# A mixture-of-experts stage over a packed list of 71 blocks, loaded by indirect DMAs, with a contiguous row order

**Profiler page.** The page is one execution under the profiler, slowest core; times in us unless marked ns, Lnnn a source line. Parts: engine busy times, 40 slices in busy tenths (PEclk is TensorE's granted clock), DMA queues, the critical chain, the costliest instruction groups (busy, mean ns, idle before and its releaser), DMA issues. The chain is left out here.

```text
span 2856.6 us, 53922 instructions
## 1 busy us (share of the span) xinstructions
PE 2464.2 (86%) x16096; PEld 2082.2 (73%) x16096; DVE 1965.3 (69%) x4134; ACT 1112.4 (39%) x1600; POOL 1404.8 (49%) x1257
## 2 busy tenths in 40 slices
PE   3779731989969999999999999999949999999945
PEld 1222211667758999999999999999948888888944
DVE  4889976966656667666676766667627777777843
ACT  3554443357743333333333333333314333333413
POOL 1775511656653445455545545555434655555620
PEclk9888955999988999999999999999969999999965
DMA  8442936012235000000000000000012222222259
GB/s 194 116 129 68 269 75 134 0 44 73 73 111 174 18 17 15 12 16 17 17 17 17 15 13 15 15 13 14 11 40 70 68 75 77 72 62 66 76 192 293
DMA packets 201330, 199.63 MB, mean 70 GB/s; under 512 B 21214, under 2 KB 173788, under 8 KB 200192
## 3 DMA queue, kind: packets, MB, share of 16 engines
q1 hardware_dynamic: 172032, 133.12, 17.6%
q10 hardware_dynamic: 10752, 33.04, 3.8%
q0 software_dynamic: 18432, 32.34, 3.4%
HBM read 100.58 MB, written 96.99 MB: 69 GB/s over the span
## 5 line engine op out<-in xcount | busy, mean ns | idle before, releaser
L1972 POOL DMA_INDIRECT slots_x<-xg,sslot x256 | 253.4, 990 | 504.8 <-DVE sslot L1724 367.8
L1133 PE MATMUL ps<-va,pt 128*128 128x129 f32 x4096 | 498.0, 274 | 0.0
L844 ACT ACTIVATE pt<-ps 128x512 f32<-128x512 f32 x512 | 299.6, 596 | 485.0 <-PE ps L932 470.7
L1133 PEld LDWEIGHTS ps<-va,pt 128*128 128x128 f32 x4096 | 480.7, 191 | 3.5
L1996 POOL DMA_INDIRECT y_tok<-ye,ids x320 | 321.4, 1005 | 248.6 <-DVE ye L1787 157.1
L1667 DVE TENSOR_REDUCE nmax<-ps 128x1 f32<-128x1024 f32 x256 | 305.3, 1214 | 14.9 <-PE ps L1144 12.2
L1243 PE MATMUL ps<-w_sb,hm 128*128 128x128 f32 x2560 | 309.7, 281 | 0.0
L1243 PEld LDWEIGHTS ps<-w_sb,hm 128*128 128x128 f32 x2560 | 303.6, 198 | 0.1
L930 PE MATMUL ps<-qt,xt 128*128 128x256 f32 x1024 | 296.4, 289 | 1.5 <-DVE qt L1732 1.4
L932 PE MATMUL ps<-qt,xt 128*128 128x256 f32 x1024 | 289.3, 283 | 0.0
L931 PE MATMUL ps<-qt,xt 128*128 128x256 f32 x1024 | 289.1, 282 | 0.0
(11 more groups left out here) (306 smaller groups left out, 5419.1 us busy)
## 6 DMA issues: line engine op xcount, KB each, us to landing
slots_x<-p SPq DMA_DIRECT2D x80, 288.0 KB, 4.1
xe<-slots_x SPq DMA_DIRECT2D x80, 288.0 KB, 3.0
xin<-in_x SPq DMA_DIRECT2D x32, 512.0 KB, 3.3
y_tok<-zeros SPq DMA_DIRECT2D x64, 256.0 KB, 3.2
hm<-y_tok SPq DMA_DIRECT2D x32, 512.0 KB, 5.1
out<-ot ACTq DMA_DIRECT2D x32, 512.0 KB, 4.0
xc<-in_x SPq DMA_DIRECT2D x48, 256.0 KB, 5.6
res<-xc SPq DMA_DIRECT2D x32, 256.0 KB, 6.9
```

The lines of the kernel that those rows point to most:

```text
L844: nc.scalar.activation(pt[:, qq % 2, 2 * kp:2 * kp + 2, :], ps[:, 4 + kp % 2, :].rearrange("p (k n) -> p k n", k=2), ACT.Exp).then_inc(exp ...
L1133: ins = mm(ps[:, 6 + q % 2, 0:C + 1], pt[:, q // 2 % 2, k, q % 2 * P:(q % 2 + 1) * P], va[:, k, :], start=(k == 0), stop=(k == TILES - 1))
L1972: g.indirect_dma_start(slots_x, bass.IndirectOffsetOnAxis(sslot[:, k:k + 1], 0), xg[:, k, :], None, bounds_check=SLOTS - 1, oob_is_err=Fal ...
```

**Starting point.**

| | before |
|---|---|
| time, median of 3 runs | 2851.85 us (2851.11 to 2855.9) |
| time of the profiled execution | 2858.38 us |
| its span | 2856.6 us |
| TensorE busy | 2464.2 us (86%) |
| VectorE busy | 1965.3 us (69%) |
| GpSimd busy | 1404.8 us (49%) |
| ScalarE busy | 1112.4 us (39%) |
| bytes moved by DMA | 199.63 MB in 201330 packets |

**Computes.**

```python
def _L1_ffn_ref(h, gate_w, gate_b, w1, b1, w2, b2):    # B 32, L 1024, D 128, F 512, E 8
    T = B * L
    C = max(1, math.ceil(CAPACITY_FACTOR * T / E))     # 1.25 * 32768 / 8 = 5120
    x = h.reshape(T, D)
    probs = jax.nn.softmax(x @ gate_w + gate_b, axis=-1)
    idx = jnp.argmax(probs, axis=-1)
    prb = jnp.take_along_axis(probs, idx[:, None], axis=1)[:, 0]
    one_hot = jax.nn.one_hot(idx, E, dtype=jnp.float32)
    pos = (jnp.cumsum(one_hot, axis=0) * one_hot).sum(-1).astype(jnp.int32) - 1
    kept = pos < C
    buf = jnp.zeros((E, C, D), dtype=h.dtype).at[idx, jnp.where(kept, pos, C)].set(x, mode='drop')
    hmid = jax.nn.relu(jnp.einsum('ecd,edf->ecf', buf, w1) + b1[:, None, :])
    ybuf = jnp.einsum('ecf,efd->ecd', hmid, w2) + b2[:, None, :]
    y = ybuf[idx, jnp.minimum(pos, C - 1)] * (prb * kept)[:, None]
    return jnp.nan_to_num(y.reshape(B, L, D), nan=0.0, posinf=10000.0, neginf=-10000.0)
```

**Change tried.** The list of blocks is packed: an expert has at most one block that isn't full, so 64 + 7 = 71 blocks hold every kept token. The counts of all tokens are turned, on the chip, into two rows of indices for each of the 71 blocks (`where`): which 512 slots to read and whose weights. GpSimd casts an index into `here` and issues an indirect DMA with it, one for the tokens of a block and one for its weights. The weights, both biases and both matrices, lie in one row of 1,156 values for each partition, and are loaded, split (`w1p`) and copied (`w2`) for each block; a block beyond the last reads 512 extra slots of zeros. All four ReLUs of a block are on ScalarE. Both loads of block n+4 are issued in GpSimd's step for block n, ahead of its scatter. In `slots_x`, `y_tok` and the tokens' numbers, a partition now has adjacent rows in place of rows 128 apart, so a piece of a block is 2,304 bytes long where it was 576, a piece of an image of `y_tok` 4,096 where it was 512, and the zero fills have such long pieces too.

```diff
@@ -28,12 +28,13 @@
 TILES = HW // P
 FF, E = 512, 8
 FT = FF // P
-FA, FV = FT - 1, 1
 CAP = -(-5 * B * HW // (4 * E))
 BLOCK = 512
 BLOCKS = CAP // BLOCK
 BT = BLOCK // P
 SLOTS = E * CAP
+USED = B * HW // BLOCK + E - 1
+W_ROW = 2 * FF + FT + C
 ROW = C + 16
 WARM = 6
 LN_EPS = 1e-5
@@ -161,10 +162,11 @@
     d["wqkv"] = np.concatenate([W_q.T, W_k.T, W_v, np.tile(W_v[0:1], (P, 1))], 1)
     d["gate_w"] = gate_w
     d["gate_b"] = np.tile(gate_b[None, :], (P, TILES))
-    d["w1"] = w1
-    d["b1"] = b1.reshape(E, FT, P).transpose(2, 0, 1).reshape(P, E * FT)
-    d["w2"] = w2.reshape(E, FT, P, C)
-    d["b2"] = np.tile(b2.reshape(1, E * C), (P, 1))
+    d["w_rows"] = np.concatenate([w1, b1.reshape(E, FT, P).transpose(0, 2, 1),
+                                  w2.reshape(E, FT, P, C).transpose(0, 2, 1, 3).reshape(E, P, FT * C),
+                                  np.tile(b2.reshape(E, 1, C), (1, P, 1))], 2).reshape(E * P, W_ROW)
+    d["blocks"] = np.concatenate([np.tile(np.arange(USED)[None, :], (P, 1)), np.tile(np.arange(BLOCKS)[None, :] * BLOCK, (P, 1)),
+                                  np.arange(P)[:, None]], 1)
     eye = np.eye(P, dtype=np.float32)
     same = np.tile(np.eye(DS, dtype=np.float32), (G, G))
@@ -178,7 +180,7 @@
-    slots_x = nc.dram_tensor("slots_x", (SLOTS, ROW), F32, kind="Internal").ap()
+    slots_x = nc.dram_tensor("slots_x", (SLOTS + BLOCK, ROW), F32, kind="Internal").ap()
...
@@ -372,13 +377,13 @@
         exp_scope = ExitStack()
         es = lambda n, s, dt=F32: sb(n, s, dt, exp_scope)
-        w1 = es("w1_sb", [P, 2, FF])
+        es("where_kept", [P, USED, 2], I32)
+        es("here_kept", [P, 2, 2], I32)
+        wr = es("wr", [P, 2, W_ROW])
         w1p = es("w1p", [P, 2, 2, FF], F32R)
-        w2 = es("w2_sb", [P, 2, FT, C])
-        b1 = es("b1_sb", [P, E * FT])
-        b2 = es("b2_sb", [P, E * C])
+        w2 = es("w2_sb", [P, 2, FF + C])
         xe = es("xe", [P, 2, BT, ROW])
-        meta = es("meta", [P, E * BLOCKS * BT, 2])
+        meta = es("meta", [P, USED * BT, 2])
         ids = es("ids", [P, 2, BT], I32)
         xet = es("xet", [P, 2, 2, BLOCK], F32R)
         hm = es("hm", [P, 2, FT, BLOCK])
...
@@ -550,8 +556,8 @@
             with sp.Fori(0, BG - 1) as i:
                 sp.wait_ge(x3_free, i + 1)
                 load_x3(i + 1)
-            rows = SLOTS // P
-            flat = slots_x.rearrange("(n p) c -> p n c", p=P)
+            rows = (SLOTS + BLOCK) // P
+            flat = slots_x.rearrange("(n p k) c -> n p (k c)", p=P, k=4)
             for n in range(4, 12):
                 ch0 = 64 if n < 8 else 96
@@ -568,7 +574,7 @@
                     sp.wait_ge(zero_set, 1)
                     with sp.Fori(0, rows // 4) as i:
-                        sp.dma_start(flat[:, bass.ts(i, 4), :], blank[:, :].rearrange("p (n c) -> p n c", n=4)).then_inc(zero_st, 16)
+                        sp.dma_start(flat[bass.ds(i, 1), :, :].rearrange("n p w -> p (n w)"), blank[:, :]).then_inc(zero_st, 16)
                     sp.wait_ge(mr_ready, 1)
                     sp.dma_start(mlp1[:, :], d["mlp1"]).then_inc(mlp1_ld, 16)
                 if 5 <= n <= 8:
@@ -593,58 +599,21 @@
             sp.wait_ge(k_free, 1 + B)
             for tile, name in ((wqkv, "wqkv"), (gw[:, :], "gate_w"), (gb[:, :], "gate_b"), (rank[:, :], "rank"),
-                               (first[:, :], "first")):
+                               (first[:, :], "first"), (numbers[:, :], "blocks")):
                 sp.dma_start(tile, d[name]).then_inc(aw_ld, 16)
             sp.wait_ge(zeros_set, 1)
-            y_rows = y_tok.rearrange("(n k p) c -> n p k c", k=4, p=P)
+            y_rows = y_tok.rearrange("(n p k) c -> n p (k c)", k=4, p=P)
             with sp.Fori(0, B * HW // N512) as i:
-                sp.dma_start(y_rows[bass.ds(i, 1), :, :, :].rearrange("n p k c -> p (n k) c"),
-                             zeros[:, :].rearrange("p (k c) -> p k c", c=C)).then_inc(y_zero, 16)
+                sp.dma_start(y_rows[bass.ds(i, 1), :, :].rearrange("n p w -> p (n w)"), zeros[:, :]).then_inc(y_zero, 16)
             sp.wait_ge(y_zero, 16 * CHUNKS)
-            sp.wait_ge(scat_st, B * TILES * 16)
-            sp.wait_ge(route_done, 1)
-            sp.dma_start(b1[:, :], d["b1"]).then_inc(eb_ld, 16)
-            sp.dma_start(b2[:, :], d["b2"]).then_inc(eb_ld, 16)
-            x_blocks = slots_x.rearrange("(n j p) c -> n p j c", j=BT, p=P)
-            def load_block(n, s):
-                sp.dma_start(xe[:, s, :, :], x_blocks[bass.ds(n, 1), :, :, :].rearrange("n p j c -> p (n j) c")).then_inc(xe_ld[s], 16)
-            def load_weights(e, s):
-                sp.dma_start(w1[:, s, :], d["w1"][bass.ds(e, 1), :, :].rearrange("e k n -> k (e n)")).then_inc(ew_ld[s], 16)
-                sp.dma_start(w2[:, s, :, :], d["w2"][bass.ds(e, 1), :, :, :].rearrange("e f k n -> k (e f) n")).then_inc(ew_ld[s], 16)
-            def next_blocks(n0, pairs):
-                with sp.Fori(0, pairs) as i:
-                    for s in range(2):
-                        n = n0 + i * 2 + s
-                        sp.wait_ge(xe_full, n + 1)
-                        sp.wait_ge(meta_ready, n + 1)
-                        load_block(n + 2, s)
-            load_block(0, 0)
-            load_weights(0, 0)
-            load_block(1, 1)
-            load_weights(1, 1)
-            next_blocks(0, BLOCKS // 2)
-            with sp.Fori(0, E // 2 - 1) as ep:
-                for s in range(2):
-                    n0 = ep * (2 * BLOCKS) + (1 + s) * BLOCKS
-                    sp.wait_ge(d_full, n0 + 2)
-                    load_weights(ep * 2 + s + 2, s)
-                    next_blocks(n0, BLOCKS // 2)
-            next_blocks((E - 1) * BLOCKS, BLOCKS // 2 - 1)
             for s in range(2):
-                sp.wait_ge(y_st[s], 16 * BT * (E * BLOCKS // 2))
-            y_images = y_tok.rearrange("(b k p) c -> b p k c", k=TILES, p=P)
+                sp.wait_ge(y_st[s], 16 * BT * ((USED + 1 - s) // 2))
+            y_images = y_tok.rearrange("(b p k) c -> b p (k c)", k=TILES, p=P)
             def load_image(b, p):
-                sp.dma_start(yt[:, p, :].rearrange("p (k c) -> p k c", c=C),
-                             y_images[bass.ds(b, 1), :, :, :].rearrange("b p k c -> p (b k) c")).then_inc(yt_ld[p], 16)
+                sp.dma_start(yt[:, p, :], y_images[bass.ds(b, 1), :, :].rearrange("b p w -> p (b w)")).then_inc(yt_ld[p], 16)
             load_image(0, 0)
             load_image(1, 1)
...
@@ -875,42 +844,33 @@
             nc.scalar.activation(ex[:, 0, 0:1], rank[:, 0:1], ACT.Exp)
             all_turns(act, turn)
-            act.wait_ge(eb_ld, 32)
             act.sem_inc(xet_hi, 2)
-            act.sem_inc(hm_a, FA)
-            def high_weights(e_loads, s):
-                act.wait_ge(ew_ld[s], e_loads)
-                copy(w1p[:, s, 0, :], w1[:, s, :]).then_inc(w1_hi, 1)
-            def block(n, s, loads, e):
+            act.sem_inc(hm_a, FT)
+            def block(n, s, loads):
+                act.wait_ge(wr_ld[s], loads)
+                wait_at_least(act, u_full, n * FT - FT)
+                copy(w1p[:, s, 0, :], wr[:, s, 0:FF]).then_inc(w1_hi, 1)
                 act.wait_ge(xe_full, n + 1)
                 copy(xet[:, s, 0, :], bank(s)).then_inc(xet_hi, 1)
                 act.wait_ge(xe_ld[s], loads)
                 act.sem_inc(act_chain, 1)
                 copy(meta[:, bass.ds(n * BT, BT), :], xe[:, s, :, C:C + 2]).then_inc(meta_ready, 1)
-                for f in range(FA):
+                for f in range(FT):
                     act.wait_ge(u_full, n * FT + f + 1)
                     if f == 0:
                         act.wait_ge(d_full, n + 1)
                     act.sem_inc(act_chain, 1)
-                    nc.scalar.activation(hm[:, s, f, :], bank(2 + f), ACT.Relu, bias=b1[:, bass.ds(e * FT + f, 1)]).then_inc(hm_a, 1)
-            def expert(ep, we, last):
-                e = ep * 2 + we
-                with act.Fori(0, BLOCKS // 2) as i:
-                    for s in range(2):
-                        block(e * BLOCKS + i * 2 + s, s, e * (BLOCKS // 2 * 16) + i * 16 + 16, e)
-                if not last:
-                    high_weights(ep * 32 + 32 + 32 * we, 1 - we)
-            high_weights(32, 0)
-            with act.Fori(0, E // 2 - 1) as ep:
-                for we in range(2):
-                    expert(ep, we, False)
-            for we in range(2):
-                expert(E // 2 - 1, we, we == 1)
+                    nc.scalar.activation(hm[:, s, f, :], bank(2 + f), ACT.Relu, bias=wr[:, s, FF + f:FF + f + 1]).then_inc(hm_a, 1)
+                act.wait_ge(y_free, n + 1)
+                copy(w2[:, s, :], wr[:, s, FF + FT:W_ROW]).then_inc(w2_ready, 1)
+            for n in range(2):
+                block(n, n, 16)
+            with act.Fori(0, USED // 2 - 1) as i:
+                for s in range(2):
+                    block(i * 2 + 2 + s, s, i * 16 + 32)
```

(234 more changed lines are left out.)

**Effect.** The kernel now needs 7.2% more time.

| | before | after |
|---|---|---|
| time, median | 2851.49 us (4 runs) | 3055.89 us (3053.92 to 3057.01, 4 runs) |
| span of the profiled execution | 2856.6 us | 3053.5 us |
| last scatter into `slots_x` to last scatter into `y_tok` | 607.4 us | 814.1 us |
| from there to the end | 118.2 us | 112.7 us |

The ratio is 1.0718, 95% interval [1.0703, 1.0733]: slower by 7.2%. The profiled spans differ by 196.9 us, and the expert stage alone by 206.7 us. The last stage gives 5.5 us back, and the stages ahead of the experts ended 4.2 us earlier in this execution.

What follows compares the result with a forecast made beforehand. The prediction took GpSimd to bound the expert stage after the change, where TensorE had before. From 2852 us, +153 for the expert stage, -15 for the last stage and +5 for the list and first gathers gave 2995 us, range 2915 to 3085.

Steps and rivals of the forecast that it cites:

- The binding engine moves from TensorE to GpSimd: Expert stage: TensorE sets the pace before at 7.4 us a block, GpSimd after at about 10.5 us; +153 us.
- Working out the list and the first gathers: Making the block list and starting the first loads of the expert stage: about 5 us added.
- How a block's 10.5 us were made up: GpSimd's block in the expert stage: 5.2 us scatters, 2 x 1.7 gathers with casts, 1.7 VectorE on `ye`, semaphore hops of 0.2.
- An indirect DMA costs GpSimd about 1.0 us, whatever it moves: Expert stage: a scatter's 1.01 us plus some 0.3 us of issue, taken for all six issues of a block, 7.9 us.
- TensorE's clock as a second cost: Expert stage: if the half idle TensorE loses clock, the ring through the up matmuls grows and the time nears 3080 us.
- The last stage gives 15 us back: Last stage, bound by its DMAs: loads of y with 4 KB rows in place of 512-byte pieces save some 15 us.
- The strongest counter-case, that the gathers hide in GpSimd's idle time,: Expert stage: TensorE stays the limit, nine blocks fewer save 67 us, last stage 15: 2770 us; faster had chance 0.10.

**Why the prediction was right in sign and range, and what it missed.**

**The main cause.** The change took 9 of 80 blocks away from TensorE, which set the pace, and gave GpSimd two indirect DMAs, for tokens and weights, and two index copies for each block that is left. GpSimd then needed 11.1 us a block, in series, where TensorE had needed 7.4. 71 blocks at 11.1 are 788 us against 80 at 7.4, 592 us: 196 of the 204 us by which the kernel became slower. With both loads as direct DMAs on the sync queue and the rest of the 71 block stage kept, the kernel took 2752 us, some 300 us less, at 6.8 us a block. With the weights' gather alone off GpSimd it took 2894 us, at 8.8 us a block; with one index copy less 2976 us, at 10.0 us a block. The time fell as GpSimd's serial work fell, until TensorE was busy throughout. (The two kernels with direct DMAs load fixed rows, so most blocks meet another expert's weights, and each was timed once; 162 and 304 us are far more than the 11 us by which 13 executions of the kernel before lie apart.)

**The binding engine moves from TensorE to GpSimd: right.** The forecast was 10.5 us a block, 746 us in all; measured were 11.1 us. Its time, 2995 us, was 61 us too low, inside the range of 2915 to 3085. The size of the block accounts for 71 x 0.6 = 43 us of the miss, and the last stage for 10. Working out the list and the first gathers were put at 5 us: the first scatter into `y_tok` began 38.3 us after the last into `slots_x`, where it had been 29.8, so they cost 8.5.

**How a block's 10.5 us were made up: wrong, and the sum came near because two errors offset.** The forecast put VectorE's two operations on `ye` (the buffer of results that GpSimd scatters), about 1.7 us, in series between the gathers and the scatters. In the trace `ye` is freed as the weights' gather is being issued, and VectorE is done by the time GpSimd has cast the indices of the scatters, so they cost at most 0.06 us. What the forecast lacked is the gap between an index copy and the DMA that reads the index. GpSimd waits for the copy's own signal there, and the DMA starts 0.9 to 1.0 us after the copy; 0.3 us had been counted, the distance of a DMA behind a DMA. Three such gaps a block are 2.9 us in place of 0.9. From 10.5 us, VectorE's wait and the hops beyond the index cast take off 1.3, and cheaper index copies (0.21 us, 0.39 counted) 0.4; the gaps add 2.0 and the weights' gather, 1.27 us on average, 0.3, which makes 11.1. In the rows of the kernel before, 9 of 40 scatters had followed their cast with that gap, 8.6 us in all; the other gaps were hidden behind the wait for `ye`. With one copy for both indices the gap ahead of the weights' gather shrank from 0.91 to 0.32 us and the kernel took 79 us less: 0.80 us a block, 57 us, for the copy and the gap, and the rest from the weights' gather (1.27 to 1.04 us) and the index cast (0.58 to 0.50). So the gap is time on the path.

**An indirect DMA costs GpSimd about 1.0 us, whatever it moves: right but for one.** Scatters of 512 bytes a row took 1.02 us, gathers of 2,304 bytes 1.06, gathers of 4,624 bytes 1.03 to 1.08 at the start of the stage. Later these took 1.04 and 1.51 us in turn, 1.27 on average, and the longer ones are not a matter of bytes: the gathers of 2,304 bytes took 1.07 and 1.55 us in turn when they stood in that place. The section "Anatomy of one DMA — SWDGE (gpsimd) path" in the page "DMA: Bandwidth & Descriptors" of the Trainium skill calls descriptor generation small and variable; in this kernel it is neither small nor hidden, since six of them a block are 6.4 us of GpSimd's 11.1. The landing is another matter. The first weights of the stage, with ScalarE's first copy of them:

```profile
2127.90 1.08 POOL L1945 DMA_INDIRECT wr<-in_w_rows,here  x1 [0.95 <-POOLq L65]
...
2130.07 1.03 POOL L1945 DMA_INDIRECT wr<-in_w_rows,here  x1 [0.89 <-POOLq L65]
...
2132.11 0.63 ACT L641 ACTIVATE w1p<-wr 128x512 fp32r<-128x512 f32 x1 [22.04 <-DMA wr<-in_w_rows,here]
```

GpSimd was busy for 1.08 us, and ScalarE began on the data 4.2 us after the issue. That agrees with the page "Perfetto Trace Analysis" of the Trainium skill, section "DMA Instruction — SWDGE (GPSIMD)", by which the recorded end is the end of descriptor generation and not that of the data. With loads issued blocks ahead that latency stays off the path.

**TensorE's clock as a second cost: not on the path.** The granted clock was 0.87 after and 0.96 before, and an up matmul took 0.51 us where it had taken 0.40. The forecast kept this for the upper end of its range. As GpSimd got quicker and TensorE idled less, the clock rose: 0.92 in 2400 to 2600 us with one index copy, with TensorE busy for 155 of 200 us; 0.95 and 168 us with direct weights; 1.00 and all 200 us with both loads direct. GpSimd's own operations and gaps fill the 300 us of the changed kernel, with no wait for TensorE in them, so the lower clock cost nothing there.

**The last stage gives 15 us back: right in sign, three times too large.** It gave 5.5 us, and 4.6 us with the row order alone. The step assumed that loads of y in 4 KB pieces cost what the 4 KB stores cost, 35.2% of the queues in the last 132 us; they fell from 44.6% to 40.2% only. It also took all that the queues save to be time: loads and stores together took 10 us less of the queues (79.8% to 72.2%), and the stage is 5.5 us shorter. What fills the rest was not looked into. The row order alone in the old kernel was worth 8 us in all.

**The strongest counter-case, that the gathers hide in GpSimd's idle time,** was given as 2770 us. With the gathers away from GpSimd the kernel took 2752 us, which is near it by offsetting errors: the case kept 7.4 us a block, and TensorE needed 6.8, which is 43 us, while the last stage gave 5.8 us and not 15, 9 us less. TensorE's clock was 1.00 there in place of 0.96, and its four waits for tokens in 300 us, 14.0 us in all, one at each change of the expert, were gone. The gathers could not hide: GpSimd had only about 1.8 us idle a block (71.0 us for 40 blocks in front of the scatters), and the forecast's own prices for the new work, two issues at 1.3 us and two casts at 0.39, make 3.4; it measured 4.7.

**What to carry to other kernels.**

Before loads move to an indirect DMA, add up the issuing engine's whole serial time for a step: issues, index copies, and the gap behind each copy, which is three times that between two DMAs. Fewer steps on the engine that bounds the kernel pay only while every other engine's step stays shorter; here 11% fewer blocks cost 7%, and the same 71 blocks with their loads on the sync queue, though of fixed rows, gave 3%. Indices that are known ahead should be prepared in one copy; one copy less was worth 79 us, with the DMA that no longer stood right behind a copy. Preparing them further ahead was not tried. A run that meets its expected time still needs its terms read: the kernel with one index copy and the row order alone both came within 2 us, and neither by the terms that were expected.

**What the runs showed of the hardware that was not expected.**

- An indirect DMA behind a copy that writes its index starts 0.9 to 1.0 us after the copy's end, but for a rare one of up to 3.4 us; behind another DMA, 0.30 to 0.32 us. It is the same for copies of one, two and four values a partition.
- TensorE ran at a granted clock of 1.00 throughout 300 us in which it was never idle, at 6.8 us a block.
- A gather that began 0.08 to 0.09 us after VectorE's first operation on `ye` took GpSimd 1.5 us; one that began 0.01 to 0.02 us after it took 1.03 to 1.07. In the changed kernel (weights' gather) and with direct weights (tokens' gather) the two came in turn, with the parity of the block. With one index copy VectorE's operation began in the middle of the tokens' gather, which took 1.05 us throughout; the weights' gather, 0.65 us or more behind that operation in most blocks, took 1.01. Why was not looked into.
- In the kernel before, an index cast took 0.26 us when it ended before VectorE's `COPY_PREDICATED` on `ye` began (at 2407.95 us) and 0.71 us when the two ran side by side (at 2401.25 us). The 0.39 us that the forecast took for a cast is a mean of the two kinds; in the changed kernel it took 0.58.
